# Each transfer of 125 partitions issued as two, of 112 and of 13 partitions

## The edit

Transfers whose tile has 125 partitions (R) go through a new helper, which issues rows 0 to 111 and rows 112 to 124 as transfers of their own. Each half adds 16 to the semaphore, so the waits for them count twice as much. The gathers and scatters of GpSimd, the transfers of 128 partitions and the rest of the program stay as they are.

```diff
+SPLIT = 112
...
+            def load_rows(sem, dst_, src_):
+                for a, b in ((0, SPLIT), (SPLIT, R)):
+                    sp.dma_start(dst_[a:b], src_[a:b]).then_inc(s(sem), 16)
...
-                load(f"group_in{g % LN}", n_x[g % LN], rows_of(x, g))
+                load_rows(f"group_in{g % LN}", n_x[g % LN], rows_of(x, g))
...
-                load(f"third_in{c % ATTRS}", attr_s[:, c % ATTRS], attr_v[c])
+                load_rows(f"third_in{c % ATTRS}", attr_s[:, c % ATTRS], attr_v[c])
...
-                load(f"rows_out{g % LN}", rows_of(xn_rows, g), n_x[g % LN])
+                load_rows(f"rows_out{g % LN}", rows_of(xn_rows, g), n_x[g % LN])
...
-                load("m_xn", xn_in, rows_of(xn_rows, g))
+                load_rows("m_xn", xn_in, rows_of(xn_rows, g))
...
-                load("self_out", rows_of(self_rows, g), l_self)
+                load_rows("self_out", rows_of(self_rows, g), l_self)
...
-                load("m_stored", rows_of(mix_rows, g), m_o)
+                load_rows("m_stored", rows_of(mix_rows, g), m_o)
...
-                load("m_whole", m_x, rows_of(x, g))
-                load("m_whole", m_xr, rows_of(xn_rows, g))
+                load_rows("m_whole", m_x, rows_of(x, g))
+                load_rows("m_whole", m_xr, rows_of(xn_rows, g))
...
-                    load(f"group_in{g % CBUF}", to[g % CBUF], rows_of(rows, g))
+                    load_rows(f"group_in{g % CBUF}", to[g % CBUF], rows_of(rows, g))
...
-                load(f"rows_out{4 + b % 2}", out[R * b:R * (b + 1)], o_out[b % 2])
+                load_rows(f"rows_out{4 + b % 2}", out[R * b:R * (b + 1)], o_out[b % 2])
...
-                freed(act, s("self_out"), 16 * i)
+                freed(act, s("self_out"), 32 * i)
```

More of the change, by code:

```diff
@@ L343, in x_in @@
                 freed(sp, s("turned"), g - LN + 1)
-                freed(sp, s(f"rows_out{g % LN}"), 16 * (g // LN))
-                load(f"group_in{g % LN}", n_x[g % LN], rows_of(x, g))
+                freed(sp, s(f"rows_out{g % LN}"), 32 * (g // LN))
+                load_rows(f"group_in{g % LN}", n_x[g % LN], rows_of(x, g))
             for g in range(LN):
@@ L481, in _ @@
             sp.wait_ge(s("m_o_ps"), GROUPS)
-            sp.wait_ge(s("self_out"), 16 * GROUPS)
-            sp.wait_ge(s("m_stored"), 16 * GROUPS)
+            sp.wait_ge(s("self_out"), 32 * GROUPS)
+            sp.wait_ge(s("m_stored"), 32 * GROUPS)
             group_in(0)
@@ L492, in _ @@
             load("b3_in", b3_bc.rearrange("p e n -> p (e n)"), eb3.rearrange("e n -> (e n)")[None, :].to_broadcast([128, EXPERTS * D]))
-            sp.wait_ge(s("m_stored"), 16 * (GROUPS + 1))
+            sp.wait_ge(s("m_stored"), 32 * (GROUPS + 1))
             for g in range(2, GROUPS):
@@ L527, in _ @@
             for k in range(2):
-                sp.wait_ge(s(f"rows_out{4 + k}"), 16 * (GIN[4 + k] + BLOCKS // 2))
+                sp.wait_ge(s(f"rows_out{4 + k}"), 32 * (GIN[4 + k] + BLOCKS // 2))
         @block.gpsimd
@@ L572, in attr_times @@
                 h = c % ATTRS
-                pool.wait_ge(s(f"third_in{h}"), 16 * (c // ATTRS + 1))
+                pool.wait_ge(s(f"third_in{h}"), 32 * (c // ATTRS + 1))
                 pool.tensor_tensor(attr_s[:, h], attr_s[:, h], awe[:, None, :].to_broadcast([R, CHUNK, ED]),
@@ L597, in _ @@
             for k in range(LN):
-                pool.wait_ge(s(f"rows_out{k}"), 16 * GIN[k])
+                pool.wait_ge(s(f"rows_out{k}"), 32 * GIN[k])
             for p in range(HS):
@@ L613, in _ @@
             for k in range(LN):
-                pool.wait_ge(s(f"rows_out{k}"), 16 * ((GROUPS + LN - 1 - k) // LN))
+                pool.wait_ge(s(f"rows_out{k}"), 32 * ((GROUPS + LN - 1 - k) // LN))
             pool.memset(ring[:, :, D:D + 1], 1.0).then_inc(s("ring_ones"), 1)
@@ L643, in residual @@
                 pool.wait_ge(s("have"), 1)
-                pool.wait_ge(s(f"group_in{k}"), 16 * GIN[k] + 48 * (g // CBUF + 1))
+                pool.wait_ge(s(f"group_in{k}"), 32 * GIN[k] + 96 * (g // CBUF + 1))
                 for j in range(2):
@@ L1001, in tile_turn @@
             def tile_turn(k):
-                pe.wait_ge(s(f"third_in{k % 3}"), 16 * (AIN[k % 3] + QS // HS + k // 3 + 1))
+                pe.wait_ge(s(f"third_in{k % 3}"), 16 * (2 * AIN[k % 3] + QS // HS + k // 3 + 1))
                 freed(pe, s("g_xT"), k - 1)
@@ L1286, in p1_statistics @@
                 own = Own(v, s("p1a_own"), 4, g)
-                v.wait_ge(s(f"group_in{g % LN}"), 16 * (g // LN + 1))
+                v.wait_ge(s(f"group_in{g % LN}"), 32 * (g // LN + 1))
                 if g % 2 == 0:
@@ L1449, in one_hots @@
                 h = n % HS
-                v.wait_ge(s(f"third_in{h}"), 16 * (AIN[h] + n // HS + 1))
+                v.wait_ge(s(f"third_in{h}"), 16 * (2 * AIN[h] + n // HS + 1))
                 freed(v, s("lr_used"), n - HS + 1)
@@ L1530, in m_project @@
                 own = Own(v, s("mb_own"), 7, g)
-                v.wait_ge(s("m_xn"), 16 * (g + 1))
+                v.wait_ge(s("m_xn"), 32 * (g + 1))
                 freed(v, s("m_T"), g)
@@ L1555, in m_last @@
                 v.wait_ge(s("m_rstd2"), g + 1)
-                v.wait_ge(s("m_stored"), 16 * (g + 1))
-                v.wait_ge(s("m_whole"), 32 * (g + 1))
+                v.wait_ge(s("m_stored"), 32 * (g + 1))
+                v.wait_ge(s("m_whole"), 64 * (g + 1))
                 affine(own, m_z2, mv2, rstd2, 4, 5, m_o, "m_affine")
@@ L1679, in _ @@
             v.wait_ge(s("soft_v"), 5)
-            v.memset(mark[:], 0.0).then_inc(s("m_stored"), 16)
+            v.memset(mark[:], 0.0).then_inc(s("m_stored"), 32)
             v.wait_ge(s("blk_in"), 16)
@@ L1691, in _ @@
             v.wait_ge(s("summed"), STEPS)
-            v.wait_ge(s("m_stored"), 16 * (GROUPS + 1))
+            v.wait_ge(s("m_stored"), 32 * (GROUPS + 1))
             den = accv[:, :, D]
@@ L1707, in residual @@
                 k = g % CBUF
-                v.wait_ge(s(f"group_in{k}"), 16 * GIN[k] + 48 * (g // CBUF + 1))
+                v.wait_ge(s(f"group_in{k}"), 32 * GIN[k] + 96 * (g // CBUF + 1))
                 for j in range(2):
@@ L1726, in rows @@
                 v.sem_inc(s("c_t"), 1)
-                v.wait_ge(s(f"group_in{g % CBUF}"), 16 * GIN[g % CBUF] + 48 * (g // CBUF + 1))
+                v.wait_ge(s(f"group_in{g % CBUF}"), 32 * GIN[g % CBUF] + 96 * (g // CBUF + 1))
                 v.scalar_tensor_tensor(c_x1[k], c_x1[k], 0.0, c_x2[g % CBUF], ALU.max, ALU.add).then_inc(s("c_x1"), 1)
@@ L1872, in combine @@
                 v.wait_ge(s(f"rows_in{b % 4}"), 96 * GROUPS + 32 * (b // 4 + 1))
-                freed(v, s(f"rows_out{4 + b % 2}"), 16 * (GIN[4 + b % 2] + b // 2))
+                freed(v, s(f"rows_out{4 + b % 2}"), 32 * (GIN[4 + b % 2] + b // 2))
                 if b == 0:
```

## The computation

```python
xn = _layernorm(x, axis=-1)
x = x + gnn(xn, edge_attr_64, node_vec1, src, dst, W_self, W_func, W_att) + mix(xn[None], Wq, ..., ln2_b)[0]
x = x + ffn(_layernorm(x, axis=-1)[None], router_w1, ..., expert_b3)[0]

# gnn: e = leaky_relu([z[src], z[dst], w] @ W_att.T); alpha = softmax of e over the edges of one target
#      agg = segment_sum(alpha * z[src], dst); h + relu(h @ W_self.T + agg)
# mix: q, k, v; out = phi(q) @ sum(phi(k) v) / (phi(q) . sum(phi(k))); two layer norms, a feed-forward of 1024
# ffn: router, top 2 of 6 experts, three 256x256 products each, weighted sum
```

## The kernel as it stood

| | |
|---|---|
| device time, median of 3 runs (range) | 2652.82 us (2647.08 to 2660.84) |
| the profiled execution's own time | 2649.88 us |
| its span in the profile | 2648.1 us |
| TensorE matmul busy | 1973.0 us, 75% |
| GpSimd busy | 1668.0 us, 63% |
| VectorE busy | 1542.3 us, 58% |
| ScalarE busy | 606.8 us, 23% |
| DMA queue of direct transfers | 233.99 MB, 26.5% of 16 engines |
| DMA queue of gathers and scatters | 143.66 MB, 21.9% of 16 engines |

### One profiled run, no edit

The page is one execution under the profiler, slowest core; times in us unless marked ns, Lnnn a source line. Parts: engine busy times, 40 slices in busy tenths (PEclk is TensorE's granted clock), DMA queues, the critical chain, the costliest instruction groups (busy, mean ns, idle before and its releaser), DMA issues.

```text
span 2648.1 us, 38672 instructions
## 1 busy us (share of the span) xinstructions
PE 1973.0 (75%) x11133; PEld 1559.5 (59%) x11133; DVE 1542.3 (58%) x3712; ACT 606.8 (23%) x2634; POOL 1668.0 (63%) x1277
## 2 busy tenths in 40 slices
PE   3787757765877787777787787778875556999992
PEld 1333337654666566666665665656654455888882
DVE  3655349987666666665665665656644564226263
ACT  1222228871111111111111111111101222443330
POOL 3433345668788888888888878888873176307064
PEclk8778875657988888988888898888887887999996
DMA  3333368753445544454445444455444354536363
GB/s 105 144 140 145 140 228 296 294 201 100 126 122 138 135 121 126 129 145 123 123 121 144 130 124 123 121 140 135 117 121 161 113 159 112 143 96 194 101 195 91
DMA packets 302784, 378.60 MB, mean 143 GB/s; under 512 B 111940, under 2 KB 256032, under 8 KB 299576
## 3 DMA queue, kind: packets, MB, share of 16 engines
q1 hardware_dynamic: 161132, 233.99, 26.5%
q0 software_dynamic: 141568, 143.66, 21.9%
HBM read 291.57 MB, written 84.76 MB: 142 GB/s over the span
## 4 chain that ended last, share of the span: by engine, by line
PE 28%; DMA 14%; DVE 10%; SPq 10%; issue 5%; POOL 5%; DVEq 1%; ACT 1%; ACTq 0%; POOLq 0%
PE bank L683 27%; SPq L335 10%; DMA self_rows<-l_self 9%; POOL wexp L624 3%; DMA wexp<-xn_rows,a_src 2%; DVE onehot L1647 1%; POOL g_all L670 1%; DVE work L1497 1%; PE bank L1006 1%; DMA g_all<-mix_rows 1%; DVE work L1495 1%; DVEq L1487 1%; DVE acc L1659 1%; DVE st L1277 1%; DVE work L1499 1%
## 5 line engine op out<-in xcount | busy, mean ns | idle before, releaser
L624 POOL DMA_INDIRECT wexp<-xn_rows,a_src x900 | 1124.7, 1250 | 274.0 <-issue 255.1
L683 PE MATMUL bank<-wexp,onehot 125*125 125x257 f32 x1800 | 528.6, 447 | 215.5 <-DVE acc L1659 153.4
L683 PEld LDWEIGHTS bank<-wexp,onehot 125*125 125x125 f32 x1800 | 387.6, 224 | 336.6 <-issue 233.3
L1659 DVE TENSOR_TENSOR acc<-bank,acc 125x257 f32 x450 | 190.9, 424 | 411.2 <-PE bank L683 338.3
L1647 DVE TENSOR_SCALAR onehot<-iota_r,a_rel,a_hi 125x125 f32<-125x125 f32 x900 | 293.5, 397 | 0.0
L683 PE MATMUL bank<-work,w_s 128*128 128x250 f32 x800 | 214.4, 416 | 82.1 <-ACT work L1138 81.3
L670 POOL DMA_INDIRECT g_all<-y_d,work x100 | 127.2, 1272 | 228.5 <-DMA y_d<-g_all 125.3
L683 PE MATMUL bank<-g_all 128*128 128x256 f32 x1040 | 238.1, 382 | 9.6 <-DVE g_all L1887 5.3
L683 PEld LDWEIGHTS bank<-work,w_s 128*128 128x128 f32 x800 | 166.1, 211 | 115.3 <-ACT work L1138 89.5
L574 POOL TENSOR_TENSOR wexp<-wexp,awe 125x2048 f32<-125x2048 f32 x25 | 114.1, 4565 | 185.4 <-DMA wexp<-in_attr 185.4
L683 PEld LDWEIGHTS bank<-g_all 128*128 128x128 f32 x1040 | 193.6, 191 | 35.6 <-issue 6.5
(11 more groups left out here) (264 smaller groups left out, 2800.9 us busy)
## 6 DMA issues: line engine op xcount, KB each, us to landing
wexp<-lr_d SPq DMA_DIRECT2D x75, 750.0 KB
wexp<-in_attr SPq DMA_DIRECT2D x25, 1000.0 KB
g_all<-sorted_d SPq DMA_DIRECT2D x65, 256.0 KB
y_d<-g_all SPq DMA_DIRECT2D x65, 256.0 KB, 2.6
wexp<-xn_rows,a_src POOLq DMA_INDIRECT x900, 4.2
sorted_d<-spare SPq DMA_DIRECT2D x48, 256.0 KB, 7.0
work<-xn_rows SPq DMA_DIRECT2D x38, 250.0 KB
sorted_d<-spare SPq DMA_DIRECT2D x24, 384.0 KB, 7.4
```

Of the source, the lines that this page charges most:

```text
L624: pool.indirect_dma_start(ring[:, 2 * z + k, 0:D], None, xn_rows, bass.IndirectOffsetOnAxis(ap=a_src[:, n // CS, j:j + 1], axis=0)).then_i ...
L683: return pe.matmul(o, l, r, start=first, stop=last_, **kw)
L1659: v.tensor_tensor(to, bank[3 + z % 2][0:R, 0:D + 1], to, ALU.add).then_inc(s("summed"), 1)
```

## Timing with the edit

Run time went down by 5.3%.

The changed kernel takes 2511.99 us (median of 4 runs, 2510.01 to 2516.36) where the kernel before, run beside it, takes 2653.61 us. The ratio is 0.9472, 95% interval 0.9454 to 0.9490: 5.3% faster, 142 us. The profiled execution has a span of 2514.6 us.

What follows compares the result with a forecast made beforehand. The prediction took full DMA engines, about a third of the 16, to bound the stages where the change acts, not TensorE. It summed 2653 - 65 - 10 - 55 - 5 = 2518 us, between 2450 and 2580.

Steps and rivals of the forecast that it cites:

- four terms: Savings forecast for first stage, edge loop, last residual stage and output stores: 65, 10, 55 and 5 us.
- First stage: 65 us forecast: First stage: transfers set about 12.5 us a group; without that limit TensorE sets it, some waiting left, 65 us off.
- TensorE's 232 us of work in 345 us: First stage: TensorE's work, taken to set the pace once the transfers no longer limit it.
- Edge loop: 10 us forecast: Edge loop, 640 to 1990 us: GpSimd's 900 gathers with issue, 1380 us, already fill it; only 10 us off.
- Stage of the last residual: 55 us forecast: Last residual stage: loads three times as fast, VectorE and TensorE then set the pace; 55 us off.
- Output: 5 us forecast: Output stores: 5 us off.
- The way to the slower side: Residual and first stages: issues cost, 75 more of about 2 us in each; 2750 us; slower given 0.03.

## Afterwards

### Why the prediction was right, and where it was not

The prediction said 2518 us and 2512 was measured. It was right that a few full DMA engines held the kernel back. It was wrong in what would set the first stage without them, and its four terms were off by up to 20 us; that they came out so near in the sum is luck.

**The main cause is the number of DMA engines that a transfer is spread over.** Cut at 112 and 13 partitions the kernel gained 142 us; cut at 115 and 10, with as many issues, 0.24%, some 6 us; cut at 111 and 14 it lost 370 us. The pace of the first stage follows from the starts of GpSimd's 25 attribute products, one for each group (the last two figures ahead of the shape are the first and the last start); before the change, then 115 + 10, 111 + 14 and 112 + 13:

```profile
L574 POOL TENSOR_TENSOR wexp<-wexp,awe x25: 4492/4506/5902, 46.1 to 340.6; 125x2048 f32<-125x2048 f32 x25
L579 POOL TENSOR_TENSOR wexp<-wexp,awe x25: 4492/4504/6037, 44.9 to 340.2; 125x2048 f32<-125x2048 f32 x25
L579 POOL TENSOR_TENSOR wexp<-wexp,awe x25: 4494/4497/4516, 58.1 to 503.2; 125x2048 f32<-125x2048 f32 x25
L579 POOL TENSOR_TENSOR wexp<-wexp,awe x25: 4489/4515/6852, 37.1 to 245.5; 125x2048 f32<-125x2048 f32 x25
```

That is 12.27, 12.30, 18.5 and 8.68 us a group. The runs fit one rule but for a few per cent: a transfer's partitions are dealt out to the largest number of engines up to 16 that divides them, and the fullest engine sets the stage. By it the fullest engine carries 25 rows of an uncut tile of 125, 24 with 115 + 10, 38 with 111 + 14 and 8 with 112 + 13. From 25 to 38 rows the pace follows the rows (1.52 against a measured 1.51); from 25 to 24 it should have fallen by 0.5 us and did not, and why stays open. With 8 rows something else than the transfers sets it. The packets of the direct transfers, counted in the trace by their starts and durations, show the number of engines, read as one packet for each engine: in the first stage, from 60 us on, exactly five are in flight for 73% of the time before, five for 64% with 115 + 10, three for 77% with 111 + 14, and twelve or more for 64% with 112 + 13, where for 15% none is. The rule of division is the one that the Trainium skill's "DMA: Bandwidth & Descriptors" states in "Why a DMA increments its semaphore by 16 and not by 1"; the counts in flight agree with it. The Trainium skill's "SBUF — State Buffer", in "Can I just issue two DMAs to hit both halves?", answers no, with 6% measured for two transfers at once, at partitions 0 and 64. That agrees with 115 + 10, which moved 137 GB/s against 136 in the first 345 us; 112 + 13 moved 199 GB/s inside that stage against 142, and its reason is not the halves but the count of engines.

**First stage: 65 us forecast, 84.8 us measured up to the first gather.** That full engines set it before was right: with GpSimd's product cut to 8 of 32 edges the old kernel stayed at 2654 us. The stage itself became shorter than the forecast had it: its last attribute product starts 95.1 us earlier, and from there to the first gather the changed kernel takes 245.5 us against 235.2. The step that failed is what was to set the stage without the full engines: "TensorE's 232 us of work in 345 us". TensorE's busy time was not a fixed amount. Its 128x512 products, in the first stage of the kernel before and of the changed one (count, busy us, mean ns):

```profile
L683 PE MATMUL bank<-work 128*125 128x512 f32 x168 | 112.9, 807 | 63.3 <-ACT spare L1090 63.3
L688 PE MATMUL bank<-work 128*125 128x512 f32 x159 | 83.3, 648 | 14.1 <-ACT spare L1095 14.0
```

They took 807 ns at a mean granted clock of 0.81 and 648 ns at 0.95, a mean of stretches at 1.2 and at 2.4 GHz in both. Before, TensorE was busy 206 of 270 us and idle between the groups, after, 156 of 180; for each group that is 9.3 and 7.5 us, so its busy time went down with the gaps. What sets the pace now is VectorE, busy 173.6 of 180 us, and about a third of that, some 60 us by estimate, is standing still beside GpSimd's product (the last section has the operations). With the product cut to a quarter the changed kernel took 2472 us, 40 us less; VectorE fell to 119.6 of 160 us, and TensorE then was busy 159.6 of 160 at a granted clock of 1.00, the 2.4 GHz level.

**Edge loop: 10 us forecast, nothing measured.** GpSimd's 900 gathers spanned 1404.4 us before and after, to the tenth. The reason given, that GpSimd's gathers fill the loop, was right, and the 10 us were taken off against it: 1124.7 us of gathers and 274.0 us between them, 0.3 us at a time, fill 1399 of the 1404.4 us. With the loop's transfers alone cut, the kernel took 2651.2 us, no difference from before. The chain of waits of the kernel before had put 9.2% of the span on the store of the self rows and 10.0% on the Sync queue, part of it in this stage:

```profile
by line: PE bank L683 27.1%; SPq L335 10.0%; DMA self_rows<-l_self 9.2%; issue 5.5%; POOL wexp L624 3.4%; DMA wexp<-xn_rows,a_src 2.3%; DVE onehot L1647 1.4%; POOL g_all L670 1.0%; DVE work L1497 1.0%; PE bank L1006 1.0%; DMA g_all<-mix_row
```

These waits were real, 344 us of ScalarE's for that store, but stood beside a GpSimd that was never idle for more than 0.3 us between gathers. GpSimd gathers ahead into a ring of 18 steps; while the transfers were slow its rows lay ready, and when they became fast TensorE caught up with it and waited for rows instead (164.5 us of such waits after, 58.9 before).

**Stage of the last residual: 55 us forecast, 46 measured.** The mechanism was right: Sync's issues, 37.4% of the chain in the later part of the stage, went to 4.7% of the stage. The term was sized a little too large. No run cut this stage's transfers alone; with only the first stage's transfers cut it kept 242.8 us, with only the loop's 245.9, and with all cut it had 198.0.

**Output: 5 us forecast, 2.5 measured**, which is no more than its spread over the runs that kept the transfers on few engines (423.6 to 427.2 us with 125 or 115 + 10 partitions). The four terms add up to 135 us forecast and 133.5 us in the spans. The errors of +20, -10, -9 and -2 us cancel, so by luck the total was nearer than its parts. The way to the slower side, a price of some 2 us for each issue, is answered by the Sync queue's rows and by the cut at 115 + 10: the issue of a whole tile of normalised rows took 2.06 us before and both halves 0.81 us after, and 115 + 10, with as many issues, was not slower than before.

### What to carry to other kernels

Look at the divisors of the outer size of a transfer: in this kernel's first stage 125 rows ran at 142 GB/s, the same rows as 112 + 13 at 199, with the limit elsewhere, and a cut one row lower, 111 + 14, made the kernel 511 us slower than the one at 112. A stage with a mean DMA share of a third and a Sync queue that issues without a pause is not a stage with free transfers; here it had five full engines and eleven nearly empty ones. And where an engine issues its work back to back, with 0.3 us between gathers, take its length as the floor of the stage, whatever the chain of waits shows.

### What the runs showed that was not expected

More of VectorE's work stood still under GpSimd's product once the transfers were faster. In the changed kernel the two operations that make the features of the linear attention start 0.19 us after a product, and the second ends 0.62 us after it; two rows of the order of time, VectorE's and GpSimd's (start, duration):

```profile
138.85 4.95 DVE L1344 SCALAR_TENSOR_TENSOR acc<-acc 125x256 f32<-125x256 f32 x2
...
138.66 4.52 POOL L579 TENSOR_TENSOR wexp<-wexp,awe 125x2048 f32<-125x2048 f32 x1 [5.21 <-DMA wexp<-in_attr]
```

The operation's durations (minimum, median, maximum in ns) in the kernel before and in the changed kernel:

```profile
L1339 DVE SCALAR_TENSOR_TENSOR acc<-acc x50: 405/417/426, 71.2 to 356.6; 125x256 f32<-125x256 f32 x50
L1344 DVE SCALAR_TENSOR_TENSOR acc<-acc x50: 405/419/4698, 61.7 to 273.0; 125x256 f32<-125x256 f32 x50
```

and in the changed kernel with the product cut to a quarter:

```profile
L1344 DVE SCALAR_TENSOR_TENSOR acc<-acc x50: 407/426/1393, 50.3 to 230.0; 125x256 f32<-125x256 f32 x50
```

In the kernel before, the longest took 426 ns; presumably the slower rounds kept this operation and the product apart there, which no run isolated. Two others of VectorE's met the product before, too: one of the normalisation took up to 4616 ns with a median of 406, one of its variance up to 4382 with a median of 169. The maximum follows the product's length, 4.5 us and 1.27 us. The Trainium skill's "SBUF — State Buffer", in "Who interferes with whom", says that a VectorE instruction with two inputs in SBUF shares a read port with a GpSimd instruction that reads SBUF, and that the one that comes second is blocked until the other has finished; 4698 ns under a product of 4.5 us agrees. VectorE's busy time of the whole run rose from 1542.3 to 1604.8 us with the same 3712 instructions, most of it in this operation (415 ns on average in the stage before, 1553 after, 39 times from 60 to 240 us, some 44 us by estimate). The small operation of the variance stands still for some 16 us more (986 ns on average, 19 times, where its median is 170), much as it did before (827 ns on average). Busy time is not always work.
